# Zero products ahead of two attention layers' closing work and of three split feed-forward layers

### Which function is being tuned?

```python
x = x + _layernorm(_L0_attn_ref(_layernorm(x), ...))   # layer 0: causal attention, rotary, low rank
x = x + _layernorm(_L0_ffn_ref(_layernorm(x), ...))    # layer 1: 16 experts, top 2, and a shared one
x = x + _layernorm(_L1_attn_ref(_layernorm(x), ...))   # layer 2: gated delta rule, then a dense SwiGLU
x = x + _layernorm(_L1_ffn_ref(_layernorm(x), ...))    # layer 3
x = x + _layernorm(_L2_attn_ref(_layernorm(x), ...))   # layer 4
x = x + _layernorm(_L2_ffn_ref(_layernorm(x), ...))    # layer 5: 8 experts, top 2, and two shared ones
x = x + _layernorm(_L3_attn_ref(_layernorm(x), ...))   # layer 6: causal attention with biases
x = x + _layernorm(_L3_ffn_ref(_layernorm(x), ...))    # layer 7: 16 experts

def _L3_attn_ref(x, ...):           # the end of an attention layer
    ...
    out = jnp.einsum('bhqk,bhkd->bhqd', attn, v)
    out = out.transpose(0, 2, 1, 3).reshape(B, T, D)
    out = out @ wo.T + bo

def _L3_ffn_ref(hidden_states, ...):  # an expert layer
    logits = jnp.einsum('th,eh->te', x, gate_w)
    ...
    gu = jnp.einsum('th,ehj->etj', x, w_gate_up)
    h = _swiglu(gu, I)
    y = jnp.einsum('eti,eih,te->th', h, w_down, combine)
```

### Which lines change?

In an attention layer, five zero products are issued after the last head's weighted sum, ahead of the wait for `o`, and two more ahead of the wait for `oT`. In a feed-forward layer with `split`, four are issued ahead of the wait for `x_lo` and three behind it, into the first bank of `gu`, which the first real product overwrites. In all that is 14 more in the attention layers and 21 in layers 1, 2 and 5. Nothing else changes.

```diff
@@ feed_forward
-        gu = st.ps([P, GUS, BANK])[:, :, 0:2 * T].rearrange("p e (g t) -> p e g t", g=2)
+        gu_banks = st.ps([P, GUS, BANK])
+        gu = gu_banks[:, :, 0:2 * T].rearrange("p e (g t) -> p e g t", g=2)
@@ feed_forward, tensor
             if split:
+                core.keep_busy(pe, gu_banks[:, 0, :], 4)
                 pe.wait_ge(x_lo, 1)
+                core.keep_busy(pe, gu_banks[:, 0, :], 3)
             for j in range(EARLY):
                 make_gu(j)
@@ causal_attention, tensor
             weigh(NH - 1).then_inc(o_ready, 1)
+            core.keep_busy(pe, ps[:, YB, :], 5)
             pe.wait_ge(o_sb, 1)
             for k in range(KC):
                 for t in range(NQ):
                     last = pe.transpose(ps[:, XB, (k * NQ + t) * P:(k * NQ + t + 1) * P], o[:, t, k * P:(k + 1) * P],
                                         core.ident[:])
             last.then_inc(ot_ready, 1)
+            core.keep_busy(pe, ps[:, TB, :], 2)
             pe.wait_ge(ot_sb, 1)
```

### What did one profiled run look like?

How to read it: one execution, slowest core, us unless ns; L and a number is a source line. 1 busy time by engine, 2 the same in 40 slices (tenths; PEclk the granted TensorE clock), 3 DMA queues, 4 the chain that set the end, 5 groups by cost and what they waited for, 6 DMA issues and landing times. The chain is left out here.

```text
span 807.0 us, 17937 instructions; the slowest of 8 cores (795.7 to 807.0 us)
## 1 busy us (share of the span) xinstructions
PE 736.7 (91%) x7325; PEld 595.0 (74%) x7325; DVE 517.8 (64%) x1092; ACT 377.5 (47%) x832; POOL 130.4 (16%) x119
## 2 busy tenths in 40 slices
PE   7897999788899999999999989777899999899897
PEld 2684999456688888888888755733489999847685
DVE  1663899676577768787786322574268888666443
ACT  1542665344446566565745221630257766535231
POOL 2000000181305053351503002000000000020000
PEclk8996999999898999999999999988979999999999
DMA  2004562420101012021000000221046666259400
GB/s 50 1 1 132 135 166 74 124 78 22 41 21 42 21 61 62 22 62 40 23 3 21 2 21 20 118 64 33 25 153 189 184 180 188 64 155 259 147 1 7
DMA packets 54411, 60.76 MB, mean 75 GB/s; under 512 B 8389, under 2 KB 43834, under 8 KB 54202
## 3 DMA queue, kind: packets, MB, share of 16 engines
q1 hardware_dynamic: 54330, 59.62, 25.2%
HBM read 59.48 MB, written 0.13 MB: 74 GB/s over the span
## 5 line engine op out<-in xcount | busy, mean ns | idle before, releaser
L97 PE MATMUL psum<-blank 128*128 128x512 bf16 x326 | 98.7, 436 | 17.9 <-PEq L102 6.5
L272 POOL TENSOR_TENSOR b_rstd<-b_ve,minus_half 128x2 f32<-128x2 f32 (+1 forms) x18 | 12.5, 697 | 426.5 <-DVE b_ve L222 424.8
L97 PEld LDWEIGHTS psum<-blank 128*128 128x128 bf16 x326 | 33.6, 110 | 63.3 <-issue 34.6
L2166 DVE SCALAR_TENSOR_TENSOR dh_conv<-psum,dh_w,dh_conv 128x255 f32<-128x255 f32 (+2 forms) x144 | 60.1, 473 | 15.7 <-ACT dh_conv L1925 14.7
L530 PE MATMUL psum<-m_x_h,m_w_h 128*128 128x256 f32 x308 | 64.7, 293 | 1.4 <-DVE m_w_l L615 1.4
L599 ACT ACTIVATE m_silu<-psum 128x256 f32<-128x256 f32 (+1 forms) x104 | 36.8, 355 | 58.4 <-PE psum L530 58.2
L530 PE MATMUL psum<-m_x_l,m_w_h 128*128 128x256 f32 x308 | 63.8, 290 | 0.0
L530 PE MATMUL psum<-m_x_h,m_w_l 128*128 128x256 f32 x308 | 63.4, 288 | 0.0
L530 PEld LDWEIGHTS psum<-m_x_h,m_w_h 128*128 128x128 f32 x308 | 49.6, 198 | 2.5 <-DVE m_x_l L683 1.2
L530 PEld LDWEIGHTS psum<-m_x_l,m_w_h 128*128 128x128 f32 x308 | 49.9, 199 | 0.0
L530 PEld LDWEIGHTS psum<-m_x_h,m_w_l 128*128 128x128 f32 x308 | 49.6, 198 | 0.0
(11 more groups left out here) (419 smaller groups left out, 1761.5 us busy)
## 6 DMA issues: line engine op xcount, KB each, us to landing
m_w<-in_ffn SPq DMA_DIRECT2D x50, 384.0 KB, 3.5
m_w_all<-in_ffn SPq DMA_DIRECT2D x25, 256.0 KB, 3.8
m7w_w_all<-in_ffn SPq DMA_DIRECT2D x25, 256.0 KB, 4.4
dh_w<-in_w_head SPq DMA_DIRECT2D x8, 780.0 KB, 4.4
dh_w_gate<-in_w_gatehead SPq DMA_DIRECT2D x8, 384.0 KB, 3.1
dh_w_out<-in_w_ohead SPq DMA_DIRECT2D x8, 384.0 KB, 3.1
m_w_down<-in_ffn SPq DMA_DIRECT2D x19, 128.0 KB, 3.2
m7w_w_down<-in_ffn SPq DMA_DIRECT2D x19, 128.0 KB, 4.4
```

The source lines that it names most:

```text
L97: pe.matmul(bank, self.blank[:, 0:P], self.blank[:], start=True, stop=True)
L272: pool.tensor_tensor(rstd[:], ve[:], core.minus_half[:, 0:nt], ALU.pow).then_inc(pow_out, 1)
L2166: last = dve.scalar_tensor_tensor(dst, src, tap_of(g, m, c, TAPS - 1 - back), dst, ALU.mult, ALU.add)
```

### What were the times without the change?

| | before |
| --- | --- |
| time, median of 3 runs | 810.62 us |
| the three runs | 872.68, 806.82, 810.62 us |
| the profiled execution | 808.86 us, span 807.0 us (slowest core) |
| TensorE busy, of the span | 736.7 us (91%) |
| VectorE / ScalarE / GpSimd busy | 517.8 / 377.5 / 130.4 us |
| mean granted TensorE clock, same core | 0.953 |
| zero products of `keep_busy` (L97) | 326, mean 436 ns |
| granted clock 589.50 to 591.50 us (the router of layer 5) | 0.50 |
| wait of TensorE behind that router, to the first gate product | 0.31 us |

### What happened to the run time?

Change in run time: -0.6%.

| | before | after |
| --- | --- | --- |
| time, median of 22 runs each | 811.63 us | 804.98 us |
| ratio of times | | 0.994, 95% interval 0.9915 to 0.9965 |
| the profiled execution | 808.86 us, span 807.0 us | 808.1 us, span 806.1 us |
| spans of the eight cores | 795.7 to 807.0 us | 787.7 to 806.1 us |
| mean granted clock, by core | 0.952 to 0.960 | 0.957 to 0.978 |

Executions in which one die ran at a visibly lower clock than the other (up to 882.79 us) are in the medians and left out of the ratio. By the ratio the kernel became 0.6% faster, some 4.9 us; the two medians differ by 6.65 us.

A forecast was written before the change was run, and what follows sets the result against it. TensorE at half clock was taken to set the end where the change acts; 2.5 + 1.6 - 0.4 - 1.3 - 0.1 gave 2.3 us, or about 3; 808.7 minus 3 gave 805.8 us, range 802 to 810.5.

The forecast's parts named there:

- First output projection: First attention's output projection, at half clock before: if zero products hold the clock, some 3 us go, most of it counted.
- The boundary behind it only moves earlier: Boundary behind the first attention's projection: paced by VectorE, GpSimd and load issue, so it only moves earlier.
- Last attention: Last attention's projection: already at full clock, so nothing gained, or 0.1 us lost.
- Layer 1: First split expert layer: 3.3 us at half clock would be 1.7, half of that gain counted; products 0.4 us late.
- the 1.6 us: Start of expert layer 1: the gain if 3.3 us at half clock became 1.7 at full clock.
- Dense part of layer 2: Dense layer: it waited 4.94 us, so the products are free; 1.6 us at stake, half counted.
- Layer 5: Comes in at half clock: first products pushed back 2.7 us, about half given back, 1.3 us lost unless clock returns earlier.
- The strongest way to the other side: Whole kernel: the clock falls anyway and the products only delay, 0.4 + 2.7 + 0.3 us, so 812 us.

### Why the total came out as forecast, and the steps behind it only in part

The main cause of the 0.6% is TensorE's clock at the ends of the two attention layers. Zero products laid into two waits there kept it at full: the first attention's output projection, up to the copy of its result, went from 6.16 to 3.48 us, and the last attention's projection and the boundary behind it from 10.00 to 8.15 us. For the products in the feed-forward layers no gain is shown. With the attention layers' products alone the kernel was at 0.9931 of its time before (interval 0.9893 to 0.997); with the feed-forward layers' products alone at 0.9981 (0.9948 to 1.0015); with the attention layers' products cut from 512 to 16 columns at 1.0004 (0.9967 to 1.0041). The last shows that it is neither the presence of the instructions nor their place, but the work that they stream, which keeps the granted clock at 1.00. On the one core of eight where the narrow products kept it too, that first stage took 3.48 us as well.

- **First output projection: forecast 3 us gained (most of it counted), 2.7 measured. Right.** It fell from 6.16 to 3.48 us in the mean of the cores, and half-clock time in it from 5.90 us to none. The five and two products fitted into waits of 1.17 and 0.67 us, of which 0.08 and 0.24 us were left.
- **"The boundary behind it only moves earlier", as VectorE, GpSimd and the issue of loads pace it. Right in size for the first attention, where it went from 9.89 to 10.29 us.** These 0.4 us cannot be laid to the change: in the kernels with the feed-forward layers' products alone and with the narrow products, where the projection was slow as before, it took 10.25 and 10.22 us. The issue of layer 1's loads fits as the pace: the last load of the boundary had been issued 0.38 to 0.41 us ahead of the router on all sixteen cores of the two traces.
- **Last attention: forecast nothing or 0.1 us lost, 1.85 us gained. Wrong, and the largest miss.** The step that failed was the reading that its projection already runs at full clock, taken from the trace of one core, core 5. On that core the clock fell only at 754.8 us, behind the projection; on the other seven it fell within it, though on two of them only 0.2 us before its end. And the boundary behind this projection, taken as paced by other engines, was not: at half clock its own zero products, 5.94 us of them on core 0, delayed the transposes by 1.74 us past the tile they waited for. With the clock held, that lag is 0.06 us. In the mean it fell from 1.80 to 0.18 us.
- **Layer 1: forecast half of 1.6 us gained (the half was a guess), 0.4 lost; 1.15 us lost (0.83 against the kernel with the attention layers' products alone, 63.37 us). Wrong in both terms.** The 0.4 was for seven products of 1.5 us in all in a wait of 1.12 us. On cores at full clock they made the first gate product later by only 0.05 us (2.21 us behind the router, in place of 2.16); the loss came from half clock. The fall of the clock comes from the wait between the boundary's last product and the router (1.9 to 3.5 us after the change), ahead of the inserted seven. On four cores all seven ran at half clock, on the other four the clock fell 0.5 to 1.2 us after the first of them, and the first gate product was pushed back by 1.17 us in the mean. With that wait filled by ten more products, half-clock time from the router through the first 12 us of gate products fell from 4.14 to 0.42 us; seven cores had none, and the eighth still had 1.34 us of the wait. Second, the 1.6 us were never there, as TensorE does not set the end of this stretch: on those seven cores the last gate product came 62.74 to 62.76 us behind the router, against 63.05 in the mean before. From the first product that VectorE forms behind the silu, its conversions and routing work take 7.8 us in every kernel measured (means 7.82 to 7.90), in which it is some 94% busy, and the last gate product follows 49.9 us later in all of them. TensorE at half clock was busy there, and was not what set the end. Only its first set of gate and up products is on the path, through the time from the router to that first product of VectorE: 5.30 us before, 6.49 after, 5.18 with the wait filled.
- **Dense part of layer 2: forecast half of 1.6 us gained; 0.8 measured. Right in size, and not firm:** the cores of one execution lie far apart, 19.3 to 23.0 us before and 19.2 to 21.7 after. The same stretch took 21.35 and 21.80 us in the two runs without the feed-forward layers' products, and 20.57 and 20.87 in the two others with them. Half-clock time in its first 12 us fell from 1.87 to 0.11 us; three of eight cores had more than 1 us of it before, and core 5 was one of them.
- **Layer 5: forecast 1.3 us lost; 0.6 measured, and nothing in the run with the feed-forward layers' products alone (110.43 us against 110.52). Oversized.** The step that failed was to take the layer as coming in at half clock everywhere, from one core. It does so on three of the eight before and on three after. On the three after, VectorE's first product behind the silu came 6.74 to 6.89 us behind the router, and the layer took 111.83 to 111.99 us; before, the two cores at half clock through all of the start took 111.07 us, so such a core lost 0.8 to 0.9 us. The other five came to that product after 4.78 to 4.80 us and lost nothing up to there. Three of these still took 1.1 to 1.5 us longer in all than the other two, at full clock and in later parts of the layer, and on one of them ScalarE waited 7.3 us for weights against 1.4 us on a quick core. So a part of the 0.6 us is not from the products, as far as shown.

The total came out right in part by luck, because misses cancelled. Among the stages it was some 1.9 us more than forecast at the last attention, and 0.8 us less in the feed-forward layers, which were to lose 0.1 us net (0.4 + 1.3 - 1.6) and lost 0.9 (1.15 - 0.82 + 0.60). In the time itself, the forecast of 805.8 us set out from 808.7 us, 2.9 us under the 811.63 of 22 runs, and took off 3 us (the terms themselves came to 2.3), where the kernel gained 4.9 us by the ratio; 804.98 was measured. The strongest way to the other side, that the clock falls regardless of the products and the time goes to 812 us, did happen in layer 1 and cost more there than was said, 1.15 us against 0.4, but it did not happen at the first attention's projection, and at the last attention's boundary on one core of eight.

The Trainium skill, on the page "TensorE: Matmul & The Clock Gate", section "Part 1: The HAM clock gate (the "warmup" mystery)", says that the half rate is the resting state and activity releases it. By that rule wide products in a wait should keep what narrow ones lose, and the traces agree: 3.48 us against 5.81 us for the same projection. The same section says that one and the same kernel shows 6, 11 or 14 slow products at its start and calls this "run-variable". No run here measures that for the start of a kernel; what the trace before the change shows is a spread between the cores of one execution, where at the last attention the fall of the clock came 0.9 to 1.9 us behind the first product of the projection.

### What carries over to other kernels?

A half-clock stretch is worth money only where TensorE sets the end: look at which engine beside it is busy almost without a break (here VectorE, 7.4 of 7.8 us), and count only the part ahead of that engine's first work. Where zero products are laid into a wait, put them ahead of the fall, in the wait that causes it; behind it they run at half speed and delay the real work (1.17 us in layer 1), as zero products that were already there do (1.80 us in the last boundary). Read the clock of a short stretch on every core before calling it full or half: one core's trace said "full" where seven of eight showed a fall.

### What did the runs show of the hardware that had not been expected?

- A float32 projection that kept TensorE busy did not bring the clock back: it stood at 0.50 from 58.8 to 66.8 us on core 5 with 6.41 us of work in it. It came back only after further zero products of the boundary. Why is left open.
- The same program on the same chip has its half-clock stretches at other places on each core: 64.7 to 78.2 us of them in all before, 35.3 to 68.8 after. On two cores before and one after, a stretch of 17.1 us lay in the last attention layer, which the change does not touch up to its end; the change does not explain such differences of single cores, and where the slowest core has such a stretch it is in the measured time.
